# Dense-expert loops rebuilt: a selector over the whole array, h in PSUM, GpSimd's low weight parts, a router by max and match_replace

**Trace summary.** The page is one execution under the profiler, slowest core; times in us unless marked ns, Lnnn a source line. Parts: engine busy times, 40 slices in busy tenths (PEclk is TensorE's granted clock), DMA queues, the critical chain, the costliest instruction groups (busy, mean ns, idle before and its releaser), DMA issues. The chain is left out here.

```text
span 687.5 us, 10636 instructions; the slowest of 8 cores (669.6 to 687.5 us)
## 1 busy us (share of the span) xinstructions
PE 592.1 (86%) x3716; PEld 479.3 (70%) x3716; DVE 444.6 (65%) x1088; ACT 327.4 (48%) x729; POOL 242.8 (35%) x238
## 2 busy tenths in 40 slices
PE   4999968986897899899899988896888778779997
PEld 4999935544886899855578877753565556578886
DVE  2777677994796476758645243269886244667996
ACT  5877628984543655334455542103244122354552
POOL 2655440111442445045846432123333011044442
PEclk8999988998999899978788876879799958869999
DMA  8950056004704700060000047030000293200000
GB/s 272 321 180 1 1 170 214 1 2 153 223 1 144 232 1 1 1 215 1 1 1 0 1 160 248 0 104 0 1 1 0 77 350 151 85 0 1 1 2 15
DMA packets 4068, 57.33 MB, mean 83 GB/s; under 512 B 560, under 2 KB 816, under 8 KB 1840
## 3 DMA queue, kind: packets, MB, share of 16 engines
q1 hardware_dynamic: 4016, 56.66, 25.1%
HBM read 56.40 MB, written 0.26 MB: 82 GB/s over the span
## 5 line engine op out<-in xcount | busy, mean ns | idle before, releaser
L1029 POOL TENSOR_TENSOR exact_parts<-arena,exact_parts 128x512 fp32r<-128x512 f32 (+1 forms) x43 | 54.4, 1265 | 75.8 <-PE bank L1074 52.3
L217 POOL TENSOR_TENSOR arena<-arena 128x1 f32<-128x1 f32 x24 | 12.8, 551 | 102.7 <-DVE arena L201 102.7
L1152 DVE TENSOR_TENSOR exact_parts<-arena,exact_parts 128x256 fp32r<-128x256 f32 x43 | 48.1, 1120 | 0.1
L1046 PE MATMUL bank<-exact_parts 128*128 128x256 f32 x164 | 45.6, 306 | 0.0
L1047 PE MATMUL bank<-exact_parts 128*128 128x256 f32 x164 | 44.7, 301 | 0.0
L178 PE MATMUL bank<-const_sb 128*128 128x128 f32 x176 | 29.8, 339 | 12.9 <-PEq L2713 5.3
L1108 ACT ACTIVATE arena<-bank 128x256 f32<-128x256 f32 x43 | 16.5, 383 | 51.0 <-PE bank L1051 50.8
L1092 ACT ACTIVATE exact_parts<-arena 128x768 fp32r<-128x768 f32 (+1 forms) x43 | 35.1, 817 | 11.0 <-DVE x_tokens L846 5.7
L178 PEld LDWEIGHTS bank<-const_sb 128*128 128x128 f32 x176 | 27.7, 248 | 16.8 <-DMA const_sb<-in_const 4.4
L1071 PE MATMUL bank<-exact_parts 128*128 128x256 f32 x86 | 28.4, 330 | 9.6 <-DVE exact_parts L1152 6.4
L1046 PEld LDWEIGHTS bank<-exact_parts 128*128 128x128 f32 x164 | 34.5, 210 | 0.5 <-issue 0.4
(11 more groups left out here) (376 smaller groups left out, 1910.9 us busy)
## 6 DMA issues: line engine op xcount, KB each, us to landing
arena<-in_w_L3f SPq DMA_DIRECT2D x1, 9616.0 KB, 33.5
arena<-in_w_L0a SPq DMA_DIRECT2D x7, 1280.0 KB, 22.4
arena<-in_w_L2a SPq DMA_DIRECT2D x1, 6800.0 KB, 23.7
arena<-in_w_L1a SPq DMA_DIRECT2D x1, 6280.0 KB, 24.4
arena<-in_w_L1x SPq DMA_DIRECT2D x1, 6272.0 KB, 23.0
arena<-in_w_L0f SPq DMA_DIRECT2D x1, 6088.0 KB, 23.3
arena<-in_w_L1f SPq DMA_DIRECT2D x1, 3608.0 KB, 13.9
arena<-in_w_L3sel SPq DMA_DIRECT2D x1, 1408.0 KB, 6.0
```

The source lines that it names most:

```text
L1029: nc.gpsimd.tensor_tensor(exact(wl[:, i % LOW_SLOTS, 0:IN]), chunk_w[:, c, 0:IN], wh[:, i % SLOTS, 0:IN], ALU.subtract).then_inc(wl_in_don ...
L1046: nc.tensor.matmul(bank, high[:, j, :], xh[:, j % KD, :], start=(j % KD == 0), stop=False)
L1152: nc.vector.tensor_tensor(exact(hl[:, i % 2, :]), h[:, i % 2, :], hh[:, i % 2, :], ALU.subtract).then_inc(hl_done, 1)
```

**Timings so far.**

| | before |
| --- | --- |
| median of 3 runs | 689.71 us (689.59 to 691.44) |
| profiled execution, span of its slowest core | 687.5 us |
| PE busy | 592.1 us, 86% |
| DVE busy | 444.6 us, 65% |
| ACT busy | 327.4 us, 48% |
| POOL busy | 242.8 us, 35% |
| VectorE's multiplications in the loop, L1134 and L1141, mean | 425 ns each |
| ScalarE's rounding of weights, L1092, 128x768 | 837 ns |
| VectorE's low part of the down weights, L1152, mean | 1120 ns |

**Task.**

```python
x = x + _L3_ffn_ref(_layernorm(x), gate_w, w1, w2, shared_w1, shared_w2)

def _L3_ffn_ref(x, gate_w, w1, w2, shared_w1, shared_w2):
    shared_out = _silu_and_mul(xf @ shared_w1.T) @ shared_w2.T
    probs = softmax(xf @ gate_w.T)
    routing_weights, selected = top_k(probs, 6)
    combine = zeros((T, 16)).at[arange(T)[:, None], selected].add(routing_weights)
    gate_up = einsum('th,eoh->teo', xf, w1)
    act = _silu_and_mul(gate_up)
    moe_out = einsum('te,tei,ehi->th', combine, act, w2)
    return moe_out + shared_out
```

**Modification.** The selector and the transposed shares take all 128 rows of the array (the rows beyond the shares are zero) where they took 32 rows with 16 experts and 16 rows with 8. h is written into the PSUM bank that held the spread shares. GpSimd makes the low parts of all weights of a chunk, 768 columns in a gated one, where it made 512 and VectorE 256. The router finds the top experts by a sorted maximum of eight (`max`) and `match_replace` where it compared all pairs of experts, and keeps its small tensors in PSUM. The orders of the engines are changed, and the unshared layer 2 makes all its hidden parts ahead of the shares. Some offsets in SBUF move with it.

```diff
-def normalise(core, s, tokens=None):
+def normalise(core, s, tokens=None, before_low=None):
 
 
     nc = core.nc
@@ -204,6 +204,8 @@
             out = xn[:, b, :] if tokens is None else tokens[:, b, :]
             nc.vector.tensor_scalar(out, core.x[:, b, :], mv[:, b, 0:1], rstd[:, b:b + 1],
                                     ALU.subtract, ALU.mult).then_inc(xn_done, 1)
+        if before_low is not None:
+            before_low(dve)
...
-    score, chosen_by, rank, total = carve(B, E), carve(B, E), carve(B, E), carve(B)
-    share = carve(B, R)
-    share_parts, shareT = exact_carve(B, 2 * R), exact_carve(N)
...
     def share_tensor(pe):
         pe.wait_ge(share_done, 1)
         for b in range(B):
-            last = nc.tensor.matmul(turn_bank[0:2 * R, b * P:(b + 1) * P], share_parts[:, b, :], core.ident,
-                                    start=True, stop=True)
+            last = nc.tensor.transpose(turn_bank[:, b * P:(b + 1) * P], share_parts[:, b, :], core.ident)
...
-        nc.scalar.copy(exact(shareT[0:2 * R, :]), turn_bank[0:2 * R, :]).then_inc(shareT_done, 1)
+        nc.scalar.copy(exact(shareT[:, :]), turn_bank).then_inc(shareT_done, 1)
...
-        h = E // 2
-        while h:
-
-            lower, upper = (by.rearrange("p b (k n) -> p (b k) n", n=2 * h)[:, :, at:at + h] for at in (0, h))
-            blocks = ahead.rearrange("p (m r) -> p m r", r=2 * h * (E + 1))
-            against = lambda rows, columns: blocks[:, :, rows * E:(rows + h) * E].rearrange(
-                "p m (i f) -> p m i f", f=E)[:, :, :, columns:columns + h]
-            shape = [P, B * E // (2 * h), h, h]
-            along_rows = lambda v: v.unsqueeze(3).to_broadcast(shape)
-            along_columns = lambda v: v.unsqueeze(2).to_broadcast(shape)
-            nc.vector.tensor_tensor(against(h, 0), along_columns(lower), along_rows(upper), ALU.is_ge)
-            last = nc.vector.tensor_tensor(against(0, h), along_columns(upper), along_rows(lower), ALU.is_gt)
-            h //= 2
+        for b in range(B):
+            last = nc.vector.max(best[:, b, :], listed[:, b, 0:E])
         step(last)
-        step(nc.vector.tensor_reduce(rank, ahead.rearrange("p (b r) -> p b r", b=B)[:, :, 0:E * E].rearrange(
-            "p b (e f) -> p b e f", f=E), AX, ALU.add))
+        step(nc.vector.memset(best[:, :, top:8], BLANK))
+        for b in range(B):
+            last = nc.vector.match_replace(left[:, b, :], best[:, b, :], listed[:, b, :], TAKEN)
+        step(last)
...
-    first, partly, h = (carve(2, N) for _ in range(3))
+    select = exact(exact_carve(routed * P))
+    first, partly = carve(DEEP, N), carve(2, N)
...
+    h = c_bank
...
+        pool.wait_ge(s["xn_done"], B)
         for i, c in enumerate(order):
 
             pool.wait_ge(wh_done, i + 1)
             if i >= LOW_SLOTS:
                 pool.wait_ge(down_made, i - LOW_SLOTS + 1)
-            nc.gpsimd.tensor_tensor(exact(wl[:, i % LOW_SLOTS, 0:IN]), chunk_w[:, c, 0:IN], wh[:, i % SLOTS, 0:IN],
-                                    ALU.subtract).then_inc(wl_in_done, 1)
+            nc.gpsimd.tensor_tensor(exact(wl[:, i % LOW_SLOTS, :]), chunk_w[:, c, :], wh[:, i % SLOTS, :],
+                                    ALU.subtract).then_inc(wl_done, 1)
...
+            high_passes(0)
+            if i > 0:
+                low_passes(0)
+            if gated:
+                high_passes(1)
+            if i == 0:
+                low_passes(0)
+            if gated:
+                low_passes(1)
+
+        def choose(i):
+            c = order[i]
+            if c == 0:
+                pe.wait_ge(shareT_done, 1)
+                pe.wait_ge(select_done, 1)
+            if i >= 2:
+                pe.wait_ge(hl_done, i - 1)
+
+            nc.tensor.matmul(c_bank[i % 2], select[:, c * P:(c + 1) * P], exact(shareT[:, :]),
+                             start=True, stop=True).then_inc(c_made, 1)
 
         def down(i):
             pe.wait_ge(hh_done, i + 1)
             pe.wait_ge(hl_done, i + 1)
-            pe.wait_ge(wl_down_done, i + 1)
...
+        if shared:
+            for step in range(chunks + LAG):
+                if step == shared:
+                    share_tensor(pe)
+                if step < chunks:
+                    hidden(step)
+                    if step >= shared:
+                        choose(step)
+                if step >= LAG:
+                    down(step - LAG)
+        else:
+            for i in range(chunks):
+                hidden(i)
+            share_tensor(pe)
+            for step in range(chunks + 1):
+                if step < chunks:
+                    choose(step)
+                if step >= 1:
+                    down(step - 1)
...
-        for step in range(chunks + 1):
-            if step == shared:
-                share_scalar(act)
-            if step < chunks:
-                act.wait_ge(g_made, step + 1)
-                if step >= 2:
-                    act.wait_ge(h_done, step - 1)
-                nc.scalar.activation(first[:, step % 2, :], g_bank[step % 2],
-                                     ACT.Silu if gated else ACT.Copy).then_inc(first_done, 1)
-            if step + 2 < chunks:
-                split(step + 2)
-            if step >= 1:
-                i = step - 1
-                act.wait_ge(h_done, i + 1)
+        if shared:
+            for step in range(chunks + 1):
+                if step >= 1:
+                    round_h(step - 1)
+                if step == shared:
+                    share_scalar(act)
+                if step < chunks:
+                    take_first(step)
+                if step + 2 < chunks:
+                    split(step + 2)
+        else:
+            for i in range(chunks):
                 if i >= 2:
-                    act.wait_ge(down_made, i - 1)
-                nc.scalar.activation(exact(hh[:, i % 2, :]), h[:, i % 2, :], ACT.Copy).then_inc(hh_done, 1)
+                    split(i)
+                take_first(i)
+            share_scalar(act)
+            for i in range(chunks):
+                round_h(i)
...
-        gate_split.split(dve)
         n_vector(dve)
 
-        def hidden(i, c):
-
-            dve.wait_ge(first_done, i + 1)
+        def hidden(i):
+            c = order[i]
             if i >= 2:
                 dve.wait_ge(hl_done, i - 1)
-            source = first
+            dve.wait_ge(first_done, i + 1)
             if gated:
                 dve.wait_ge(u_made, i + 1)
-                out = partly if c < routed else h
-                last = nc.vector.tensor_tensor(out[:, i % 2, :], u_bank[i % 2], first[:, i % 2, :], ALU.mult)
-                source = partly
-            if c < routed:
-                dve.wait_ge(c_made, c + 1)
-                if gated:
-                    last.then_inc(partly_done, 1)
-                    dve.wait_ge(partly_done, c + 1)
-                last = nc.vector.tensor_tensor(h[:, i % 2, :], c_bank[i % 2], source[:, i % 2, :], ALU.mult)
-            last.then_inc(h_done, 1)
-
-        def rests(i):
-
-            dve.wait_ge(wh_done, i + 1)
-            if i >= LOW_SLOTS:
-                dve.wait_ge(down_made, i - LOW_SLOTS + 1)
-            nc.vector.tensor_tensor(exact(wl[:, i % LOW_SLOTS, IN:W]), chunk_w[:, order[i], IN:W], wh[:, i % SLOTS, IN:W],
-                                    ALU.subtract).then_inc(wl_down_done, 1)
+            if c >= routed:
+                nc.vector.tensor_tensor(h[i % 2], u_bank[i % 2], first[:, i % 2, :], ALU.mult).then_inc(h_done, 1)
+                return
+            source = first[:, i % DEEP, :]
+            if gated:
+                source = partly[:, i % 2, :]
+                nc.vector.tensor_tensor(source, u_bank[i % 2], first[:, i % 2, :], ALU.mult).then_inc(partly_done, 1)
+                dve.wait_ge(partly_done, c + 1)
+            dve.wait_ge(c_made, c + 1)
+            nc.vector.tensor_tensor(h[i % 2], c_bank[i % 2], source, ALU.mult).then_inc(h_done, 1)
+
+        def rest(i):
+
             dve.wait_ge(hh_done, i + 1)
-            nc.vector.tensor_tensor(exact(hl[:, i % 2, :]), h[:, i % 2, :], hh[:, i % 2, :], ALU.subtract).then_inc(hl_done, 1)
+            if i >= 2:
+                dve.wait_ge(down_made, i - 1)
+            nc.vector.tensor_tensor(exact(hl[:, i % 2, :]), h[i % 2], hh[:, i % 2, :], ALU.subtract).then_inc(hl_done, 1)
 
         routing = r_vector(dve)
-        for i, c in enumerate(order):
+        if not shared:
+            for _ in routing:
+                pass
+        for i in range(chunks):
             if i < shared:
                 next(routing, None)
-            elif i == shared:
+            if shared and i >= 1:
+                rest(i - 1)
+            if i == shared:
                 for _ in routing:
                     pass
-            hidden(i, c)
-            if i >= 1:
-                rests(i - 1)
-        rests(chunks - 1)
+            hidden(i)
+            if not shared and i >= 1:
+                rest(i - 1)
```

(101 more changed lines are left out.)

19 lines of the change are left out of this document (10 added, 9 removed).

**Effect.** The edit saved 3.5% of the run time.

The changed kernel takes 666.81 us (median of 6 runs), the kernel before 689.75 us beside it; the ratio is 0.9651 (0.9616 to 0.9686), which is 24.1 us less (0.0349 of 689.75). The median of one kernel also moves, by up to some 15 us, with the clock that is granted outside the changed stages (in one execution of the kernel before, layer 1's cross-attention took 99.4 us on one core and 111.7 us on another), so the experiments are read by their ratio to the kernel before on the same chip, and above all by the lengths of the stages and the step of the loop in their traces.

A forecast was written before the change was run, and what follows sets the result against it. The prediction took TensorE to bound the kernel where the change acts: 17.8 us (selector) + 5 (stage starts) = 22.8, about 1 more for layer 2 makes 24; 689.7 - 24 = 666 us, range 657 to 678 us.

The forecast's parts named there:

- Padding the selector to 128 rows gives 17.8 us: Selector matmul, layers 3 and 0: leaving and re-entering the whole array costs 0.54 us in each of 33 routed gated chunks.
- VectorE's work was off the path in the steady loops: Steady expert loops: TensorE's matmuls bound them, so relieving VectorE there gives nothing.
- the move of the low down weights to GpSimd gives nothing: Gated chunks: GpSimd's subtraction grows to about 2.0 us, still under a 2.3 us chunk; no gain from relieving VectorE.
- The starts, 5 us from the router: Stage starts, layers 3, 0, 2: TensorE waits 3.6, 1.5, 2.0 us behind the router; 5 of 7.1 us taken as gain.
- Layer 2, forecast to gain about 1 us on its selector and more at its start: Layer 2: about 1 us for its four chunks; its 2.0 us start wait counted among the 7.1 us, hidden parts made while routing.
- the forecast's slower case: Gated chunks: h in PSUM ties ScalarE and VectorE into a 2.95 us ring against 2.81, about 695 us; chance of slower 0.05.

**Why the time was right and its main step was wrong.**

The forecast was 666 us and the measured time is 666.81 us. The sum behind it was not right in its steps: its largest term, 17.8 us, had nearly the right size, but not by the cause that it names.

**The main cause.** The loop over gated chunks, 2.81 us a step (from one chunk's first down matmul to the next one's), had two limits close together, and both had to go. The lower one was TensorE's own work: 2.65 us with a selector on part of the array, as the changed kernel with a selector on 64 rows shows (the old 32 rows were not run without the upper limit), and 2.28 us with one on the whole. Above that lay a ring, a circle of waits. VectorE's subtraction for the low part of h has all its operands in SBUF, the on-chip memory that GpSimd reads too. It stood behind GpSimd's subtraction until 0.28 us after its end, 1.52 us instead of 0.42; the down product began 0.10 us later, and GpSimd's next subtraction when that product had ended. With the selector on all rows alone, the kernel before took 688.04 us beside 691.39, and the step stayed at 2.82 us. With the selector and the new order alone (ScalarE rounds h, and VectorE makes the low parts, ahead of the next chunk's gate and multiplications) the step was 2.28 us, and the expert stages of layers 0, 2 and 3, 164.1 us together, became 22.5 us shorter, where the whole change takes 25.0. In the 33 gated routed chunks 0.53 us each makes 17.5 us. The clock does not explain it: with the selector alone layer 3's stage took 87.0 us at a mean granted clock of 0.96, and 69.0 us at 0.97 in the changed kernel.

**"Padding the selector to 128 rows gives 17.8 us": failed.** The prediction read 0.54 us around the selector as the price of leaving the whole array. That is all that a chunk took above TensorE's 19 matmuls (2.81 less 2.28 us is 0.53), whatever held it up, so the term had the size of both limits together and the name of one. With the selector alone on all rows, its 0.31 us fell to 0.12, but the idle time behind it grew from 0.11 to 0.31 us, and the first matmul of the down product still took 0.36. Once the ring was gone, a selector on 64 rows cost 0.37 us a step (0.19 on the way out and 0.19 back). That the 17.8 us came out is luck: parts of the change that the prediction had put at nothing broke the ring, and the padding alone gave 3.3 us. The Trainium skill, "TensorEngine Tiling (Array Packing)", section "Key Properties", says that changing the tiling mode drains TensorE; the 0.31 us of the selector on 64 rows and of the matmul behind it, where others take 0.12, agree.

**"VectorE's work was off the path in the steady loops": failed.** It was on the path. The row that would have shown it was on the table, under a wrong name: a subtraction of 256 columns with a mean of 1.12 us, where VectorE's other operations of that size took 0.43 to 0.48. With the selector on all rows, what freed the loop is either of two things: no subtraction with all operands in SBUF left on VectorE (step 2.28 us with h in PSUM, the banks that TensorE writes, and all low weights on GpSimd, in the old order), or the order in which the low parts are made ahead of the next chunk's multiplications (step 2.28 us with h in SBUF). The change does both. With the selector and h in PSUM alone the steps were 3.22 and 2.28 us in turn, since the wait moved to the other subtraction. That the move of the low down weights to GpSimd gives nothing, as the prediction had it, held in the changed kernel (663.89 us and 2.28 us a step with them back on VectorE); in the old order with h in PSUM it took the mean step from 2.75 to 2.28 us. The Trainium skill, "SBUF — State Buffer", section "Who interferes with whom", says that a VectorE instruction with two inputs in SBUF contends with a GpSimd instruction that reads SBUF, and that one with at most one does not, outside the two-port modes; 1.52 us against 0.42 us for the same subtraction agrees.

**The starts, 5 us from the router: nearly the size, and only in part the router.** The first down product came 13.0 us into layer 0's stage instead of 15.3, 12.4 us into layer 3's instead of 15.8, and 16.4 us into layer 2's as before, 5.7 us in all. With the old comparisons of all pairs of experts put back into the changed kernel it came after 13.1 us in layer 0 and 15.1 in layer 3: the router accounts for up to 2.7 us in layer 3, and what brought it forward in layer 0 was not told apart. With them the three stages were 9.6 us longer, but that is not what the router gave: the clock was lower, and two of the comparisons, on 64 columns, took 1.85 us each behind GpSimd's 768 columns, where they took 1.32 in the kernel before. What the prediction did not have is the step behind the first down product, the first one with a selector: it fell from 3.7 to 2.5 us in layer 0, and from 4.9 to 6.1 us, by the core, to 2.5 in layer 3.

**Layer 2, forecast to gain about 1 us on its selector and more at its start: failed.** Its stage grew from 24.4 to 26.7 us. In the four kernels with the selector on all rows that make layer 2's chunks one after another, as before, it took 21.6 to 22.5 us, and 22.5 with nothing but the selector changed, so the selector gave about 2 us. Making all hidden parts first cost some 4 us, as far as kernels that differ in other parts too can tell. From the first down product to the last matmul the changed kernel takes 8.2 us, those four 4.3 to 5.0. TensorE waits for the rounding and the subtraction of each chunk in turn, 1.3 us ahead of this stretch and 2.1 in it; and its granted clock in it is 0.50 (1.2 GHz, 0.21 us a matmul), where it is 0.95 to 1.00 in the four. All five kernels that make the hidden parts first have 0.50 there, on every core; whether the waits bring the clock down was not tested.

**GpSimd's longer subtraction, the ground of the forecast's slower case: no harm in the loops.** 1.85 us at 768 columns fits into 2.28. The 2.95 us a chunk of that case were given without a working, and no run shows them. A ring was there before the change, with TensorE's down product in it, and not after.

Added up, in the profiled executions: 17.5 us from the steps, 5.7 from the starts and 4.3 from the rest of the loops of layers 0 and 3 (21.8 us from the first down product to the last matmul, less the 17.5; most of it is the first step with a selector), less 2.3 for layer 2, make 25.2, against 25.0 in the stages and 24.1 in the time. The forecast had 17.8, 5, nothing and 1 for these. The 3.1 us by which layer 1's expert stage fell are not in this sum; whether they come from its router or from the clock there (0.87 to 0.91) was not told apart.

**What to carry to other kernels.**

A gap behind an instruction in the chain is a price of that instruction only if nothing else ends there: look in the timeline for what ended 0.1 us before the next one began. When an operation of one engine is three times as long as its equals, ask which engine's operation it ends with, and whether the two close a ring; then take one of its operands out of SBUF, or make it one step earlier. Where two limits lie within 6% of each other (2.81 and 2.65 us here), undoing the lower one alone leaves the step as it was (2.82 us), undoing the upper one alone shows only the distance between them (2.65), and only both together show their worth (2.28).

**What was not expected of the hardware.**

- A VectorE comparison of 64 columns took 1.85 us behind a GpSimd subtraction of 768 columns and 1.32 us behind one of 512, where the 32-column one that followed took 0.18: it is the length of GpSimd's instruction that such a wait costs, not its own.
- A selector on 64 rows costs as much as one on 32: 0.31 us in both. The first matmul back on the whole array took 0.31 us behind the 64 rows; behind the 32 it was measured only with the wait in it.
- A wait that is removed from one instruction can move whole to another of its kind: 1.48 us on the low part of the weights, in every other chunk, after 1.52 us on the low part of h.
- TensorE's granted clock was 0.50 (1.2 GHz) through layer 2's down products on all cores of the five kernels in which these wait for one chunk after another (2.1 us of waits in 8.2 us), and 0.80 to 1.00 on the cores of the four in which hidden matmuls lie between them.
